# Row maxima of four attention heads: from three-part products per head to leading parts alone, two heads at a time

## What was changed

The first group's maxima are computed from hi by hi alone, on 32 rows. A job now holds two heads and half of the keys: two matmuls of 32 rows and 512 keys, head 2p on rows 0 to 31 and head 2p+1 on rows 32 to 63 of the array, each into its half of the slot. There are 32 jobs as before. VectorE reduces a slot to two columns, and after the 16 jobs of a pair it joins the two halves' maxima (`join`). The rows of the first two heads are sent after jobs 17 and 21, and that of the third at the end of the stage. In the stack of the odd heads the order of two parts changes, so that hi stands on rows 32 to 63 on both sides; the sum in the scores has the same three terms.

```diff
@@ -229,6 +229,7 @@
     row_after |= {(0, t, 1): heads[1][t // 2 - 1] for t in range(2, NT, 2)}
 
 
+    pair_rows = {2 * NT + 1: 0, 2 * NT + 5: 1}
     moved_rows = heads[0][:-1] + heads[1][:-1] + bigs
     ROW_RING = 2
     ROW_BIG1 = 4
@@ -246,9 +247,7 @@
 
     front = ["stat_pre", "stat_norm", "c1", "c2", "c3", "q0", "k0", "q1", "v0", "v1"]
     maxima = [f"max_{hd}_{t}" for hd in heads[0] for t in range(NT)]
-    beside = []
-    for k in range(HG):
-        beside += extras[2 * k:2 * k + 1] + ([f"row_{heads[0][k - 1]}"] if k else []) + extras[2 * k + 1:2 * k + 2]
+    beside = extras[0:4] + [f"row_{heads[0][0]}"] + extras[4:5] + [f"row_{heads[0][1]}"] + extras[5:] + [f"row_{heads[0][2]}"]
     main = []
     for g, t in steps:
         for j in range(HG):
@@ -339,6 +338,7 @@
         den = [msh[:, 0], msh[:, 1], comb[:, 3], acc[:, 0]]
         neg_max = [sb("neg_max", [1, N], F32R)[:], stack[1][0:1, 0, 0]]
         mcol = sb("mcol", [P, G * HG + BIG, NT])
+        mhalf = sb("max_of_half", [P, HG // 2, 2, NHALF, NT])
         neg_tiles = sb("neg_max_tiles", [NT, ROW_RING, P], F32R)
         stats = sb("stats", [P, CK, NHALF, 6])
         small = [sb(f"small{i}", [P, 12, CK]) for i in range(3)]
@@ -369,6 +369,7 @@
         pv_done = sig("pv_done", (G + BIG) * NT)
         added = [sig("added_pool", len(adds[0])), sig("added_vector", len(adds[1]))]
         inverted = sig("inverted", G + BIG)
+        joined = sig("joined", HG // 2)
         out_done = sig("out_done", CK)
 
         block = ctx.enter_context(nc.Block())
@@ -401,7 +402,7 @@
                 for j in range(HG):
                     own = slice(j * HD, (j + 1) * HD)
                     for a, (hi, lo) in enumerate(((0, 1), (2, 3))):
-                        for r, part in enumerate((hi, lo, hi) if a == 0 else (hi, hi, lo)):
+                        for r, part in enumerate(((hi, lo, hi) if j % 2 == 0 else (lo, hi, hi)) if a == 0 else (hi, hi, lo)):
                             sp.dma_start(stack[g][r * HD:(r + 1) * HD, a, j].bitcast(F32), pr[own, 4 * g + part])\
                               .then_inc(stacked[g].sem, 16)
 
@@ -741,6 +742,16 @@
 
                 linear(n, f"max_{heads[g][j]}_{t}", [stack[g][0:ONES_ROW, 0, j, t * P:(t + 1) * P]], [stack[g][0:ONES_ROW, 1, j]])
 
+            def pair_max(n, pair, t, h):
+
+                job = maxima[(pair * NT + t) * NHALF + h]
+                slots.wait_free(pe, n, job)
+                for i, out in enumerate(halves(slots.tile(job))):
+                    j, rows = 2 * pair + i, slice(i * HD, (i + 1) * HD)
+                    mm = pe.matmul(out, stack[0][rows, 0, j, t * P:(t + 1) * P], stack[0][rows, 1, j, h * HALF:(h + 1) * HALF],
+                                   start=True, stop=True, tile_position=(i * HD, 0))
+                mm.then_inc(slots.full_sem(job), 1)
+
             def big_maximum(n, b, t):
                 linear(n, f"max_{bigs[b]}_{t}", [stack[0][:, 0, b, t * P:(t + 1) * P]], [stack[0][:, 1, b]])
 
@@ -748,7 +759,9 @@
 
                 job = f"row_{hd}"
                 i = G * HG + bigs.index(hd) if hd in bigs else sum(heads, []).index(hd)
-                slots.wait_free(pe, n, job, [f"max_{hd}_{NT - 1}"])
+                slots.wait_free(pe, n, job, [f"max_{hd}_{NT - 1}"] if hd not in heads[0] else [])
+                if hd in heads[0]:
+                    pe.wait_ge(joined.sem, joined.at(n, heads[0].index(hd) // 2 + 1))
                 if hd in moved_rows:
                     mm = pe.transpose(slots.tile(job)[0:NT, 0:P], mcol[:, i], ident)
                 else:
@@ -830,13 +843,14 @@
             def entry(n, follows):
 
                 pe.wait_ge(stacked[0].sem, stacked[0].at(n, 24 * 16))
-                for j in range(HG):
-                    for t in range(NT):
-                        group_max(n, 0, j, t)
-                        if j and t == 5:
-                            row(n, heads[0][j - 1])
-                        if t % 2 and 2 * j + t // 4 < len(extras):
-                            extra(n, extras[2 * j + t // 4], t // 2 % 2)
+                for i in range(HG * NT):
+                    pair_max(n, i // (2 * NT), i // NHALF % NT, i % NHALF)
+                    j, t = i // NT, i % NT
+                    if i in pair_rows:
+                        row(n, heads[0][pair_rows[i]])
+                    if t % 2 and 2 * j + t // 4 < len(extras):
+                        extra(n, extras[2 * j + t // 4], t // 2 % 2)
+                row(n, heads[0][2])
 
                 pe.wait_ge(ones_set.sem, ones_set.at(n, 2))
                 pe.wait_ge(stacked[1].sem, stacked[1].at(n, 24 * 16))
@@ -995,12 +1009,27 @@
                 dve.wait_ge(acts.sem, acts.done(n, f"po{d}"))
                 step(dve.tensor_tensor(comb[:, d], comb[:, d], den[d], ALU.mult))
 
+            def pair_maximum(n, pair, t, h):
+                job = maxima[(pair * NT + t) * NHALF + h]
+                slots.wait_full(dve, n, job)
+                dve.tensor_reduce(mhalf[:, pair, :, h, t], slots.tile(job)[:].rearrange("p (a k) -> p a k", a=2), AX.X, ALU.max)\
+                   .then_inc(slots.free_sem(job), 1)
+
+            def join(n, pair):
+
+                for h in range(NHALF):
+                    slots.wait_drained(dve, n, maxima[(pair * NT + NT - 1) * NHALF + h])
+                dve.tensor_tensor(mcol[:, 2 * pair:2 * pair + 2], mhalf[:, pair, :, 0], mhalf[:, pair, :, 1], ALU.max).then_inc(joined.sem, 1)
+
             def entry(n, follows):
                 for j in range(HG):
                     for t in range(NT):
-                        maximum(n, heads[0][j], j, t)
+                        i = j * NT + t
+                        pair_maximum(n, i // (2 * NT), i // NHALF % NT, i % NHALF)
                         if (j, t) == (0, 3):
                             rest(n, "k1")
+                    if j % 2:
+                        join(n, j // 2)
                     if j == 0:
 
                         slots.wait_drained(dve, n, "c3")
```

## The program it belongs to

```python
qh = split_heads(sh @ wq.T)      # (8, 8 heads, 1024, 32)
kh = split_heads(enc @ wk.T)
vh = split_heads(enc @ wv.T)
scores = jnp.einsum('bhqd,bhkd->bhqk', qh, kh) / math.sqrt(hd)
probs = jax.nn.softmax(scores, axis=-1)
standard_out = jnp.einsum('bhqk,bhkd->bhqd', probs, vh)
```

## Where the time went without the edit

| what | value |
|---|---|
| median of 3 runs | 4137.44 us (4137.10 to 4138.99) |
| span of the profiled execution | 4136.7 us |
| PE, DVE, ACT, POOL busy | 86%, 66%, 34%, 36% |
| L973 reduction of a slot, 128x1024 | x640, mean 1218 ns, 256.3 us idle before it |
| L679 matmuls into a slot | x2304 in three forms, mean 457 ns |

### Its profile

One profiled execution on the slowest core, in us unless ns is written; L12 is line 12 of the kernel. 1 busy time (PEld: TensorE's weight loads), 2 busy tenths in 40 slices (PEclk: granted clock), 3 DMA queues, 4 the chain that ended last, 5 costly groups with the idle time before them and its releaser, 6 DMA issues. The chain is left out here.

```text
span 4136.7 us, 39834 instructions
## 1 busy us (share of the span) xinstructions
PE 3551.8 (86%) x13360; PEld 1989.1 (48%) x13360; DVE 2737.8 (66%) x2366; ACT 1412.0 (34%) x1487; POOL 1490.3 (36%) x616
## 2 busy tenths in 40 slices
PE   5889889889889889889889888799999789477776
PEld 2434434434434434434434433577776578255555
DVE  2875876775775776776686683577777642556766
ACT  1342352352352352352352352222222121244443
POOL 0352353353353353253263263233333300123334
PEclk8999999999999999999999999899999999689988
DMA  2101101101101101200200300100000020200000
GB/s 80 42 1 47 47 1 42 52 1 41 52 1 41 52 1 34 59 1 19 74 1 7 75 1 10 42 20 30 30 20 20 21 86 1 107 21 31 30 30 31
DMA packets 41372, 134.79 MB, mean 33 GB/s; under 512 B 8544, under 2 KB 9568, under 8 KB 40928
## 3 DMA queue, kind: packets, MB, share of 16 engines
q1 hardware_dynamic: 39008, 124.01, 10.2%
q0 software_dynamic: 2176, 8.39, 0.5%
HBM read 48.21 MB, written 33.55 MB: 20 GB/s over the span
## 5 line engine op out<-in xcount | busy, mean ns | idle before, releaser
L474 POOL TENSOR_TENSOR l_sums<-l_sums,l_probs 128x1024 f32<-128x1024 f32 x296 | 796.0, 2689 | 411.8 <-ACT l_probs L548 399.0
L973 DVE TENSOR_REDUCE l_mcol<-l_slot 128x1 f32<-128x1024 f32 x640 | 764.0, 1218 | 256.3 <-PE l_slot L679 248.7
L679 PE MATMUL l_slot<-l_stack 96*128 96x512 f32 (+2 forms) x2304 | 773.4, 457 | 185.8 <-ACT l_probs L548 95.6
L548 ACT ACTIVATE l_probs<-l_slot 128x1024 f32<-128x1024 f32 x640 | 635.7, 1025 | 743.4 <-PE l_slot L679 350.4
L679 PEld LDWEIGHTS l_slot<-l_stack 96*128 96x128 f32 (+2 forms) x2304 | 412.8, 199 | 637.6 <-ACT l_probs L548 229.8
L474 POOL TENSOR_TENSOR l_sums<-l_probs 128x1024 f32<-128x1024 f32 x56 | 139.4, 2490 | 608.4 <-ACT l_probs L548 596.7
L987 DVE TENSOR_TENSOR l_sums<-l_sums,l_probs 128x1024 f32<-128x1024 f32 x184 | 293.4, 1595 | 1.0
L774 PE MATMUL l_out<-l_probs,l_v 128*32 128x512 f32 x2048 | 291.8, 647 | 0.0
L811 PE MATMUL l_out<-l_probs,l_v 128*128 128x512 f32 x512 | 263.0, 640 | 21.4 <-ACT l_probs L548 21.4
L802 PE MATMUL l_slot<-l_stack 128*128 128x512 f32 x768 | 271.8, 462 | 0.0
L2097 POOL TENSOR_TENSOR l_sum<-l_sum,l_probs 128x1024 f32<-128x1024 f32 x48 | 120.9, 2519 | 212.9 <-ACT l_probs_hi L2156 212.9
(11 more groups left out here) (267 smaller groups left out, 6107.5 us busy)
## 6 DMA issues: line engine op xcount, KB each, us to landing
l_stack<-l_probs SPq DMA_DIRECT2D x384, 128.0 KB, 2.7
l_x<-x SPq DMA_DIRECT2D x32, 1024.0 KB, 5.0
l_combined<-x SPq DMA_DIRECT2D x8, 1024.0 KB, 6.2
x<-l_qm_km SPq DMA_DIRECT2D x8, 1024.0 KB, 4.1
x<-l_res SPq DMA_DIRECT2D x8, 1024.0 KB, 4.0
x<-l_x SPq DMA_DIRECT2D x8, 1024.0 KB, 4.0
out<-l_res POOLq DMA_DIRECT2D x8, 1024.0 KB, 4.5
l_w<-w SPq DMA_DIRECT2D x1, 2256.0 KB, 8.6
```

Source lines behind the costliest of these rows:

```text
L474: pool.tensor_tensor(dst, dst if t > 1 else pr[:, tile_at[hd, 0] % RING], pr[:, tile_at[hd, t] % RING], ALU.add)\
L548: act.activation(pr[:, e % RING], slots.tile(f"s_{hd}_{t}")[:], ACT.Exp, scale=scale).then_inc(exped.sem, 1)
L679: mm = pe.matmul(out, l, r[:, h * HALF:(h + 1) * HALF], start=i == 0, stop=i == len(left) - 1)
L973: dve.tensor_reduce(mcol[:, i, t:t + 1], slots.tile(job)[:], AX.X, ALU.max).then_inc(slots.free_sem(job), 1)
```

## A guess before measuring

It took TensorE as the tighter engine in the maxima stage (9.45 of 10 us busy, VectorE 7.41). 3.3 - 0.5 - 1.75 + 0.7 + 1.2 gave about 2.9 us saved a sample, 23 for eight: 4115 us, range 4094 to 4142.

## Timing with the edit

Run time stayed within half a per cent, up by 0.47%.

The changed kernel takes 4158.5 us, median of 4 runs (4154.3 to 4162.15), beside 4138.22 us for the kernel before (4137.1 to 4139.79). The ratio is 1.0047, 95% interval 1.0034 to 1.0060: slower, and outside the predicted range. The profiled execution has a span of 4160.5 us, 23.8 us more than before; its mean granted clock is 0.927, before 0.938.

What follows compares the result with a forecast made beforehand.

Steps and rivals of the forecast that it cites:

- The strips' own gain: Maxima stage: overlapping row strips save 0.55 us in six extras, some 3.3 us a sample, about 0.5 lost around the gate.
- its strongest other way: Maxima stage: strips run in turn or the clock drops, leaving only the end wait, 4149 us; slower by over 0.2%: 0.15.
- an emptier TensorE: Maxima stage, in the strongest other way: less busy TensorE is granted the lower clock for a few more microseconds.
- 1.75 us of waiting: Stage end: TensorE waits for the last reduction (1.15), the join (0.3) and the transpose (0.3) a sample.
- The 0.7 us: Inside the maxima stage: one stall of 0.7 us around a row goes, credited once a sample.
- the 1.2 us in the main loop: Main loop start: its first jobs find free slots, about 1.2 us back a sample.
- The overlap: Maxima jobs: two row strips run together, so a pair of jobs takes about 0.43 us in place of 0.85.

## Afterwards

### Why the prediction was wrong

It forecast 4115 us; 4158.5 were measured, 20.3 us more than before. Two causes made it slower. TensorE was granted the lower clock for longer in the stage of maxima while strips of 32 rows took the place of 96-row matmuls: 16.6 us in the traces, 11 by the medians of the runs. And TensorE waits at the end of that stage: 9 to 10 us in the traces, 10 to 14 by the medians. The strips' own gain, which should have outweighed both, was small. The terms below are read from one profiled execution of each kernel, per sample up to the 41st of its 80 reductions, and times eight (23 us in all):

1. **The clock, 16.6 us.** In the stages of maxima TensorE stood at its lower level of 1.2 GHz for 81.9 us, before for 24.2. With a third, useless strip added beside the two, so that 96 rows of the array worked at once, it was 38.7 us, and the kernel took 4145.2 us in place of 4158.5. The prediction's sum had no term for the clock: it priced strips by their full-clock time and had the clock only in its strongest other way, at 4149 us with the wait at the end included. It blamed an emptier TensorE there. Emptiness alone was not the reason: with the third strip TensorE was busy for 41.81 of 52.90 us of the fifth sample's stage at a clock of 0.97, in the changed kernel for 48.02 of 58.60 us at 0.83. With both heads one after the other on one strip of 32 rows, TensorE streamed as many columns in turn as with 96-row matmuls in the same order, and the clock was still lower (0.90 in that stage against 0.97; 4187.1 us against 4150.1 us). Why these strips are granted less stays open.

2. **The wait at the end, 9 to 10 us.** The prediction sent the third head's row of maxima behind the last reduction and reckoned 1.75 us of waiting a sample, but 0.7 and 1.2 us back; the step failed on what it took back. The wait is there: from the last half of an extra to the first scores it is 7.63 us, before 5.93. The 0.7 us, for a stall around a row that goes, were never to be had, since the third row had stood in time in which TensorE waited for VectorE anyway (0.40 us before each of the two jobs behind it). Of the 1.2 us in the main loop 0.3 came (16.1 us from the first scores to the 41st reduction, before 16.5). With 96-row matmuls put back in the changed kernel, its new order kept, 1.2 us a sample were lost and the kernel took 4150.1 us. The kernel before with nothing but its third row moved there was 10.2 us slower. Sending the row one step later did not bring the time back: the kernel took 4162.7 us, and between the first scores and the 41st reduction the lower clock stood 68.5 us in place of 37.6. Whether that alone gave the time back stays open.

3. **The strips' gain, 3.3 us over the eight samples in place of about 22.** An extra is a projection that TensorE makes in two halves, each followed by maxima jobs, into a slot that ScalarE copies out. The prediction took an extra with its four jobs from 5.75 to 5.2 us by a sum of two halves at 1.72 us, a pair of jobs at 0.43 (it was 0.85) and 1.3 us until ScalarE has copied. That sum gives 5.59 us for the kernel before, where 5.75 were measured, so 0.16 of the 0.55 us was no saving of the strips. 0.08 us came (5.67 us, before 5.75). The overlap was right: four strip matmuls ended 0.73 us after the first start. Missed was the change of shape: a load of 32 rows behind full ones came 0.76 us after the one before, not 0.24, and with the way back about 0.42 us of a first half is not streaming (1.91 us from the half's start to the strips and 0.66 us from there to the next half, less 1.72 and 0.43 us). Before, that rest was 0.19 us (2.76 less 1.72 and 0.85). So 0.23 of the 0.42 us that the shorter jobs save there goes to the change of shape. The Trainium skill, page "TensorEngine Tiling (Array Packing)", section "Key Properties", says that changing the tiling mode drains the TensorE. This trace agrees, by those 0.76 us. In the second half of an extra TensorE waits for ScalarE's copy in any case (3.10 us, before 2.99), so there the strips had nothing to shorten.

The page "TensorE: Matmul & The Clock Gate" of the Trainium skill, section "Why this matters for your kernels", says that a single matmul on 32 rows takes as long as one on 128, and that the gain is in running tiles together. The runs agree: two matmuls on 32 rows in turn took 0.73 us, two on 96 rows 0.73 us too, and four on two strips also 0.73 us, where four in turn on one strip took 1.19 us. With all on one strip the kernel took 4187.1 us.

In sum: new order 9.6 us (the changed kernel with 96-row matmuls against the kernel before), strips -3.3 (with the third strip against those 96-row matmuls), clock 16.6 (two strips against three), together 22.9 us. The parts are less sure than the sum. The profiled execution of the changed kernel was the slowest of its four, and the lower clock with three strips still lasted 12.9 us longer than with 96-row matmuls, so the -3.3 holds some clock. By the medians, each beside the kernel before as timed with it, 96-row matmuls in the new order lost 14.1 us, three strips 9.2 and the changed kernel 20.3: clock 11, strips -5, order 14 (10 by the kernel before with its third row moved). So the runs do not settle which of clock and order is the larger. What held of the prediction is that the two strips overlap, that VectorE's reductions keep their length (1221 ns, before 1218), and the 1.75 us of the wait itself (1.70 measured).

### What to carry to other kernels

Before pricing matmuls on strips by the time they stream, read in the profile what a change of tile shape does to the load before it, and what the clock is where such matmuls stand; a cheap added strip on idle rows tells whether the clock is the cause. A step that waits for the last result of a stage costs its wait when it stands ahead of the next stage's first work, and moving it a step on may not win that back, as here; time removed in front of a wait for another engine's copy is not saved. A credit for a stall that goes is only due if the engine was not waiting for something else then.

### What the runs showed of the hardware that was not expected

- More work made the kernel faster: a third strip of 32 rows, 256 matmuls in the run, took 13 us off (4145.2 us against 4158.5; 11 us when each is set beside the kernel before as timed with it), with 38.7 us of lower clock in the stages in place of 81.9. The three strips ran together.
- TensorE was busier where its clock was lower: 50.58 of 57.30 us at 0.90 (one strip of 32 rows), 41.81 of 52.90 us at 0.97 (three strips at once); a part of the former is only that its matmuls last longer at the lower clock.
- A load of 32 rows behind loads of 128 rows comes 0.76 us after the one before ends, where a load of 96 or 128 rows behind them leaves 0.24 us.
